# Attention over 32 images: the softmax denominators inverted in a compact layout, the ends of query chunks later in the order

### What is the reference?

```python
h = _rmsnorm(x, ln1_w)
q, k, v = h @ wq.T, h @ wk.T, h @ wv.T        # q and k are turned by cos and sin
scores = jnp.einsum('bhtd,bhsd->bhts', q, k) / jnp.sqrt(jnp.float32(HD))
scores = jnp.where(causal[None, None], scores, jnp.float32(-1e+30))
att = jax.nn.softmax(scores, axis=-1)
y = jnp.einsum('bhts,bhsd->bhtd', att, v).transpose(0, 2, 1, 3).reshape(Bx, Tx, Cx)
x = x + y @ wo.T
```

### Which lines change?

It makes six edits. The matmul that spreads the denominators and the two wide reciprocals are gone. In their place a transfer brings the four rows of denominators of a chunk (384 columns each) into a tile of 128 partitions by 12 columns, VectorE inverts that tile, a second transfer stores it to a scratch tensor in HBM, and a third loads it back with every row repeated 32 times. There are two buffers `unnormed`. The multiply and the output matmul of a chunk come at later places of the order (for the third chunk, in the turn of the next image), and the turns of queries and keys have new places. The SyncE queue issues its transfers in a new order. And an engine does no step that belongs to an image beyond the last.

```diff
...
+LAGGING = ("invert", "norm", "output")
+END_OF_CHUNK = {1: [("invert", 2)], 4: [("norm", 2)], 5: [("output", 2), ("invert", 0)], 8: [("norm", 0)],
+                9: [("output", 0)], 11: [("invert", 1)], 14: [("norm", 1)], 15: [("output", 1)]}
+TURN_AT = {3: 0, 6: 1, 7: 2, 10: 3, 12: 4, 13: 5}
...
-    for x in later:
-        order += x
-    turns_left = [("turn", c) for c in range(turns, 6)]
-    return order + [("values", x) for x in after[N_SETS]] + [("gather", 2)] + turns_left + [
-        ("denominators", 2), ("project_v", 0), ("norm", 2), ("output", 2)]
+    return order + [("values", x) for x in after[N_SETS]] + [("gather", 2), ("project_v", 0)]
...
+def owner(image, kind, x):
+
+    if kind in LAGGING:
+        return image - 1 if x == 2 else image
+    return image + {"max": 1, "shift": 1, "shift_rows": 1, "project_v": 2, "turn": 3}.get(kind, 0)
+
+
+def image_steps(image, images):
+
+    return [(kind, x) for kind, x in ORDER if 0 <= owner(image, kind, x) < images]
+
+
...
+        unnormed = [sb(f"unnormed{k}", 384) for k in range(2)]
+        recip, y = sb("recip", 384), sb("y", 384)
+        den, den_recip = sb("den", 384 // 32), sb("den_recip", 384 // 32)
...
+            def turn_denominators(m, c):
+
+                n = m.times(3, c)
+                sp.wait_ge(unnormed_ready, START + n + 1)
+                sp.dma_start(den[:, :], unnormed[n % 2][HD:P:32, :]).then_inc(den_loaded, 16)
+                rows_dram = dram["recip"].tensor
+                sp.wait_ge(inverted, START + n + 1)
+                sp.dma_start(bass.AP(rows_dram, 0, [[12, P], [1, 12]]), den_recip[:, :]).then_inc(recip_stored, 16)
+                sp.wait_ge(recip_stored, START + 16 * (n + 1))
+                if n > 0:
+                    sp.wait_ge(y_ready, START + n)
+                sp.dma_start(recip[:, :], bass.AP(rows_dram, 0, [[384, NH], [0, 32], [1, 384]])).then_inc(recip_loaded, 16)
+
+            def store_x2(m):
+                sp.wait_ge(shared_read, START + use(m, "output", 2))
+                sp.dma_start(bass.AP(dram["x2"].tensor, m.times(D * TP), [[TP, D], [1, TP]]), x2[0:D, :])\
+                  .then_inc(x2_stored, 16)
+                i, k = divmod(m.number, 2)
+                sp.dma_start(bass.AP(dram["x2"].tensor, (images + k) * D * TP + i, [[TP, D], [1, 1]]),
+                             x2[0:D, L:T], allow_slow_non_contiguous=True).then_inc(x2_stored, 16)
+
...
-                    sp.wait_ge(shared_read, START + now.times(len(SHARED), PROLOGUE_SHARED))
-                    load_z(soon)
-                    load_hn(last)
-                    copy_biased(soon)
-
-                    sp.wait_ge(max_scores, START + soon.times(N_MAX))
-                    sp.wait_ge(biased_loaded[later.slot], START + later.of_slot(16))
-                    lay_out_split(later)
-                    place_shift(soon, use(now, ("shift_rows", 0)))
-
-                    sp.wait_ge(shared_read, START + use(now, ("output", 2)))
-                    sp.dma_start(bass.AP(dram["x2"].tensor, now.times(D * TP), [[TP, D], [1, TP]]), x2[0:D, :])\
-                      .then_inc(x2_stored, 16)
-                    sp.dma_start(bass.AP(dram["x2"].tensor, (images + k) * D * TP + i, [[TP, D], [1, 1]]),
-                                 x2[0:D, L:T], allow_slow_non_contiguous=True).then_inc(x2_stored, 16)
+                    if last.number < images:
+                        sp.wait_ge(v_ready, START + now.times(1, 2))
+                        sp.wait_ge(shared_read, START + use(soon, "turn", 5))
+                        load_hn(last)
+                    if soon.number < images:
+                        sp.wait_ge(scores, START + now.times(2 * N_SETS))
+                        copy_biased(soon)
+                    if now.number > 0:
+                        earlier = turn_images(i, k - 1)[0]
+                        turn_denominators(earlier, 2)
+                        store_x2(earlier)
+                        if soon.number < images:
+                            load_z(soon)
+                    else:
+                        load_z(soon)
+                    turn_denominators(now, 0)
+                    if later.number < images:
+                        lay_out_split(later)
+                    turn_denominators(now, 1)
+                    if soon.number < images:
+                        place_shift(soon, use(soon, "shift_rows", 0))
+            final = Image(images // 2 - 1, 1)
+            turn_denominators(final, 2)
+            store_x2(final)
...
+            def end_of_chunk(m, kind, c):
+                n, w = m.times(3, c), Q_CHUNKS[c][1] - Q_CHUNKS[c][0]
+                if kind == "invert":
+                    dve.wait_ge(den_loaded, START + 16 * (n + 1))
+                    if n > 0:
+                        dve.wait_ge(recip_stored, START + 16 * n)
+                    dve.reciprocal(den_recip[:, :], den[:, :]).then_inc(inverted, 1)
+                elif kind == "norm":
+                    dve.wait_ge(recip_loaded, START + 16 * (n + 1))
+                    dve.wait_ge(unnormed_ready, START + n + 1)
+                    dve.tensor_tensor(y[:, 0:w], unnormed[n % 2][:, 0:w], recip[:, 0:w], ALU.mult).then_inc(y_ready, 1)
+                else:
+                    lo, hi = Q_CHUNKS[c]
+                    dve.wait_ge(shared_ready, START + use(m, kind, c))
+                    if c == 0:
+                        dve.wait_ge(z_loaded[m.slot], START + m.of_slot(16, 16))
+                        dve.wait_ge(x2_stored, START + m.times(32))
+                    dve.tensor_tensor(x2[0:D, lo:hi], z[m.slot][0:D, lo:hi], shared[0:D, 0:hi - lo], ALU.add)\
+                       .then_inc(shared_read, 1)
...
-                        elif kind == "denominators":
-                            w = Q_CHUNKS[x][1] - Q_CHUNKS[x][0]
-                            dve.wait_ge(shared_ready, START + use(now, (kind, x)))
-
-                            dve.wait_ge(y_ready, START + now.times(3, x))
-
-                            dve.reciprocal(recip[:, 0:w // 2], shared[:, 0:w // 2]).then_inc(recip_ready, 1)
-                        elif kind == "norm":
-                            w = Q_CHUNKS[x][1] - Q_CHUNKS[x][0]
-                            dve.reciprocal(recip[:, w // 2:w], shared[:, w // 2:w]).then_inc(shared_read, 1)
-
-                            dve.wait_ge(shared_read, START + use(now, ("denominators", x)))
-                            dve.wait_ge(recip_ready, START + now.times(3, x + 1))
-                            dve.wait_ge(unnormed_ready, START + now.times(3, x + 1))
-                            dve.tensor_tensor(y[:, 0:w], unnormed[:, 0:w], recip[:, 0:w], ALU.mult)\
-                               .then_inc(y_ready, 1)
-                        elif kind == "output":
-                            lo, hi = Q_CHUNKS[x]
-                            dve.wait_ge(shared_ready, START + use(now, (kind, x)))
-                            if x == 0:
-                                dve.wait_ge(z_loaded[now.slot], START + now.of_slot(16, 16))
-                                dve.wait_ge(x2_stored, START + now.times(32))
-                            dve.tensor_tensor(x2[0:D, lo:hi], z[now.slot][0:D, lo:hi], shared[0:D, 0:hi - lo], ALU.add)\
-                               .then_inc(shared_read, 1)
+                        elif kind in LAGGING:
+                            end_of_chunk(turn_images(i, k - 1)[0] if x == 2 else now, kind, x)
+            for kind in LAGGING:
+                end_of_chunk(Image(images // 2 - 1, 1), kind, 2)
...
-                        elif kind == "denominators":
-                            w = Q_CHUNKS[x][1] - Q_CHUNKS[x][0]
-                            pe.wait_ge(unnormed_ready, START + now.times(3, x + 1))
-                            pe.wait_ge(shared_read, START + at - 1)
-                            pe.matmul(shared[:, 0:w], chip.const(C_DEN), unnormed[:, 0:w], start=True, stop=True)\
-                              .then_inc(shared_ready, 1)
+                            turn_shift(soon, use(soon, kind, x))
                         elif kind == "output":
-                            w = Q_CHUNKS[x][1] - Q_CHUNKS[x][0]
-                            pe.wait_ge(y_ready, START + now.times(3, x + 1))
-                            pe.wait_ge(shared_read, START + at - 1)
-                            pe.matmul(shared[0:D, 0:w], chip.o_w[:, :], y[:, 0:w], start=True, stop=True)\
-                              .then_inc(shared_ready, 1)
+                            output(turn_images(i, k - 1)[0] if x == 2 else now, x)
+            output(Image(images // 2 - 1, 1), 2)
```

More of the change, by code:

```diff
@@ L926, in value_turns @@
     return turns
+LAGGING = ("invert", "norm", "output")
+END_OF_CHUNK = {1: [("invert", 2)], 4: [("norm", 2)], 5: [("output", 2), ("invert", 0)], 8: [("norm", 0)],
+                9: [("output", 0)], 11: [("invert", 1)], 14: [("norm", 1)], 15: [("output", 1)]}
+TURN_AT = {3: 0, 6: 1, 7: 2, 10: 3, 12: 4, 13: 5}
```

(96 more changed lines are left out.)

### Where does the old version spend its time?

How to read it: one execution, slowest core, us unless ns; L and a number is a source line. 1 busy time by engine, 2 the same in 40 slices (tenths; PEclk the granted TensorE clock), 3 DMA queues, 4 the chain that set the end, 5 groups by cost and what they waited for, 6 DMA issues and landing times. The chain is left out here.

```text
span 3800.7 us, 50188 instructions
## 1 busy us (share of the span) xinstructions
PE 3140.5 (83%) x18724; PEld 1407.5 (37%) x18724; DVE 2517.8 (66%) x3970; ACT 1752.6 (46%) x2747; POOL 672.3 (18%) x404
## 2 busy tenths in 40 slices
PE   6873337888888888888888886999999999999998
PEld 2321113444444444444444442333333333333333
DVE  3884434777767776777777675666666666666666
ACT  4653540444434444434444343555555555555554
POOL 0000003122221222211222211122222122122221
PEclk8986665999999999999999997999999999999999
DMA  3216754344433444333444333000001000000110
GB/s 116 87 61 170 188 144 86 54 80 81 80 63 62 79 81 78 71 65 70 80 81 81 68 58 68 23 23 23 23 23 28 26 23 23 23 23 23 29 31 12
DMA packets 87741, 238.30 MB, mean 63 GB/s; under 512 B 24704, under 2 KB 24704, under 8 KB 84204
## 3 DMA queue, kind: packets, MB, share of 16 engines
q1 hardware_dynamic: 87212, 233.66, 27.9%
q10 hardware_dynamic: 288, 1.44, 0.1%
HBM read 105.25 MB, written 81.87 MB: 49 GB/s over the span
## 5 line engine op out<-in xcount | busy, mean ns | idle before, releaser
L1270 DVE TENSOR_REDUCE a_maxima<-psum 128x1 f32<-128x512 f32 (+4 forms) x1353 | 822.6, 643 | 312.0 <-PE psum L1382 160.7
L1226 ACT ACTIVATE a_probs<-psum 128x516 f32<-128x516 f32 (+5 forms) x1152 | 628.1, 596 | 816.9 <-PE psum L1405 426.1
L1720 ACT ACTIVATE e_gate<-psum,unscale 128x512 f32<-128x512 f32 (+2 forms) x712 | 486.2, 686 | 602.3 <-PE psum L1962 592.5
L1962 PE MATMUL psum<-e_halves,w 128*128 128x512 f16 (+2 forms) x2846 | 726.7, 381 | 19.0 <-ACT e_gate L1720 19.0
L1855 DVE SCALAR_TENSOR_TENSOR e_hidden<-psum,unscale,e_gate 128x512 f32<-128x512 f32 (+2 forms) x711 | 528.1, 745 | 258.9 <-PE psum L1962 192.4
L1378 PE MATMUL psum<-a_split 96*128 96x512 bf16 (+3 forms) x1584 | 471.7, 341 | 104.4 <-DVE a_maxima L1270 92.8
L1962 PEld LDWEIGHTS psum<-e_halves,w 128*128 128x128 f16 (+2 forms) x2846 | 287.2, 107 | 501.9 <-issue 216.9
L1405 PE MATMUL psum<-a_biased 99*128 99x258 bf16 (+5 forms) x2304 | 418.2, 279 | 24.4 <-ACT a_probs L1226 17.6
L1972 PE MATMUL psum<-e_hidden,late 128*64 128x512 f32 (+1 forms) x1048 | 344.8, 629 | 62.9 <-DVE e_hidden L1855 62.5
L1177 POOL TENSOR_TENSOR a_qk<-a_by_cos,a_by_sin 96x1026 f32<-96x1026 f32 x34 | 80.2, 2358 | 1340.7 <-DVE a_x L1332 1284.5
L1423 PE MATMUL psum<-a_probs,a_values 128*32 128x258 f32 (+4 forms) x4608 | 311.3, 387 | 0.0
(11 more groups left out here) (231 smaller groups left out, 3832.6 us busy)
## 6 DMA issues: line engine op xcount, KB each, us to landing
a_biased<-a_split SPq DMA_DIRECT2D x33, 1154.2 KB, 9.6
a_split<-scratch_parts SPq DMA_DIRECT2D x204, 128.2 KB, 4.7
scratch_parts<-a_parts SPq DMA_DIRECT2D x34, 577.1 KB, 3.6
a_split<-scratch_parts SPq DMA_DIRECT2D x204, 64.1 KB, 5.0
a_hn<-scratch_hn SPq DMA_DIRECT2D x35, 256.5 KB, 5.9
e_x<-scratch_x SPq DMA_DIRECT2D x17, 513.0 KB, 4.3
e_h<-scratch_h SPq DMA_DIRECT2D x17, 513.0 KB, 5.1
a_z<-scratch_z SPq DMA_DIRECT2D x33, 256.5 KB, 4.7
```

The costliest lines, as they stand in the source:

```text
L1226: act.activation(pr[(2 * x + half) % RING][0:keys, :, 0:n], psum[0:keys, b:b + 2, 0:n], ACT.Exp, scale=HD ** -0.5)\
L1270: dve.tensor_reduce(to, got, AX_X, ALU.max).then_inc(max_taken, 1)
L1720: act.activation(gate[y % GATE_RING][0:held, :], bank[A_BANKS[y % 2]][0:held, :], ACT.Silu, scale=chip.unscale[0:held, 0:1]).then_inc(gate ...
L1962: ins = pe.matmul(to[0:held, :], weights[:, at:at + held], cut(halves[slot][b], c), start=part == 0, stop=part == 1)
```

### What were the times without the change?

| | |
|---|---|
| median of three runs | 3799.0 us (3797.8 to 3802.45) |
| the profiled execution, its own time | 3802.52 us |
| its span in the profile | 3800.7 us |
| busy over the span | TensorE 83%, VectorE 66%, ScalarE 46%, GpSimd 18% |
| mean granted clock of TensorE | 0.935 |
| one image's stretch, 1500 to 1552 us: busy | TensorE 44.36 us, VectorE 38.58 us, ScalarE 21.37 us, GpSimd 10.50 us, clock 1.00 |
| copies of the first chunk to `unnormed` in two successive images | at 1506.85 and 1558.02 us, 51.2 us apart |
| reciprocals of the denominators, first and last | 668.0 and 2327.1 us |
| first transfer of the feed-forward stage's inputs after the attention | 2337.89 us |

### What did the forecast say?

It took the attention stage, with TensorE nearly full (44.4 of 52 us), as the bound: net 2 us per image, 31 times, about 60 us, plus 27 us at the end, 3799 - 60 - 27 = 3712 us; 8 in 10 between 3655 and 3780.

### Did it help?

Change in run time: +10.4%.

After the change the kernel takes 4195.16 us (median of four runs, 4187.2 to 4200.46), before it 3798.4 us beside it: 1.104 times as long, 95% interval 1.1021 to 1.106. The profiled execution took 4193.52 us, with a span of 4191.7 us in the profile. The forecast had been 3712 us.

The account below looks back on a forecast made before the run.

Parts of the forecast that it names:

- half of the waits for maxima: Attention: TensorE waits 2.8 us per image on VectorE for maxima; removing reciprocals was to save half, 1.4 us.
- two small waits: Attention, around an image's last chunk: both waits go, making with the other savings about 5 us per image.
- shift rows that arrive late: Image boundary: it gets shorter, so shift rows, placed by two transfers in a row, come about 1 us late.
- I take 2 us per image: Attention: loss given back as VectorE waits in order at inversions for loads queued on SyncE behind large transfers.
- adverse case: Three inversions: VectorE waits about 4 us, TensorE loses 2.5 us at each; kernel about 3819 us; slower given 0.10.
- the stated range: Whole kernel: 8 in 10 between 3655 and 3780 us.
- of the three loads it named two: SyncE queue: last chunk's load behind the 1154 KB copy, 9.6 us to land; first's behind store of x, 3.4 us.
- 27 us for work no longer done on images that do not exist: Kernel's end: maxima 20 us, turns and projections some 10 us, less about 4 us for exposed transfers; taken as 27 us.

### Why was the prediction wrong?

The main cause of the 397 us by which the kernel became slower (3798 to 4195 us) is the in-order wait for the three small transfers of each chunk (the load of the denominators, the store of their inverses, the repeated load of these); the second is GpSimd's split of queries and keys into parts, which now runs beside VectorE's split of the shifts. With the three transfers taken out the kernel fell from 4195 to 3848 us; with GpSimd alone moved back to the boundary between two images it fell to 3992 us; with both it took 3694 us. The two do not quite add up (347 + 203 = 550 against 501 us), and they touch each other: with the load of the denominators alone left out (3932 us) the casts in VectorE's split of the shifts were short again, 182 ns, without a change on GpSimd.

**What was right.** The forecast's gain was 5 us per image (2.6 us of TensorE for the denominator matmuls, 1.4 us for half of the waits for maxima, which shorter work on VectorE would save, and two small waits), less 1 us for shift rows that arrive late at a shorter boundary. With both mechanisms off, an image took 49.3 us against 52.3 us: 3.0 us where 4 had been taken. It was also right about where the loads would stand, behind the copy of 1154 KB and behind the store of x, and that VectorE would wait in order.

**The step that failed: "I take 2 us per image" for these waits.** The waits of VectorE before the inversions are 269.4 us in the change, 8.4 us per image, and what the transfers cost is more: with them left out an image took 54.6 us in place of 65.3, which is 10.7 us. The forecast had an adverse case, 4 us of wait at each of three inversions and 7.5 us lost on TensorE where 2 had been taken, and gave it 3819 us. That sum has a slip: 5.5 us more than forecast is 3.5 us per image more than before, not 1.5, so its own terms give 3799 + 31 x 3.5 - 27, about 3880 us. This is outside the stated range, and still 315 us under the measured time. Its waits (12 us per image) were larger than the 8.4 measured; what TensorE loses by them was too small.

One missing piece is the granted clock. The forecast counted a gap on TensorE once. In the image looked at in the change's trace, the waits of TensorE are each followed by a stretch at the lower level: 2.09 us of work in 4 us, then a clock of 0.57; 0.89 us of work, then 0.58; and 0.50 for the 8 us after the gap at the end of the image. TensorE's busy time per image rose from 44.7 us (1393.1 us in the 1630 us from 680 us on, per 52.3 us) to 50.0 us (1540.0 in 2010 us, per 65.3 us) while 2.6 us of matmuls had been taken away: 7.9 us of the same work done more slowly. Its idle time rose from 7.6 to 15.3 us. 7.9 + 7.7 - 2.6 is the 13.0 us by which an image got longer, so about half of the loss, of both mechanisms together, is the clock. The Trainium skill, in "TensorE: Matmul & The Clock Gate", section "A second HAM failure mode: psum-queue depth-cycling", tells of a kernel whose TensorE pauses between groups of matmuls and pays for the clock's changes between the bursts. This trace agrees: waits of 1.91 and 2.94 us were followed by a clock of 0.57 and 0.58, and the granted clock from 680 to 2690 us is 0.83. In the kernel before, with 7.6 us of idle time per image, it was 0.98.

**The store and the repeated load were not costed at all.** The forecast priced, within an image, the load of the denominators alone, and of the three loads it named two. With that load left out the kernel still took 3932 us, since the store and the repeated load of the inverses take their turn in the same queue. With GpSimd moved back as well (3912 us), the store of the second chunk, behind the loads of queries and keys, landed in 4.6 instead of 1.4 us, and VectorE stood 3.1 us at the multiply; taking these two transfers out as well brought another 218 us. That is also why the load, put on ScalarE's own queue, was waited for 1.6 us per image in place of 8.4 and yet left the kernel at 3981 us: the wait for the repeated load rose from 24.8 to 120.2 us.

**A mechanism that was missed: the sixth turn moved, and GpSimd with it.** The forecast did not weigh the new places of the turns of queries and keys. GpSimd starts its 11.3 us split behind the sixth turn. Before, this was at the end of an image, and the split ran beside reductions and multiplies that read PSUM. Now it runs beside VectorE's work between SBUF tiles: the cast of 33 columns takes 2.03 us in the median instead of 0.18, the subtraction before it 2.06 instead of 0.20, the multiply of the second chunk 1.73 us in the image looked at where 0.55 is usual. TensorE waits for these at the end of each image, 148.4 us for the shift parts over the kernel where it was 49.0. The Trainium skill says this in "SBUF — State Buffer", section "SBUF: two separate sides": one pair of ports is shared, and a GpSimd operation or a VectorE operation of certain kinds (a two-port mode, or two inputs in SBUF beside a GpSimd operation that reads SBUF) holds it for a whole instruction, while the other fully blocks. The trace agrees to a tenth of a microsecond: the cast ended at 1558.63 us and GpSimd's operation at 1558.58 us. Moving GpSimd's start alone was worth 203 us.

**The end of the kernel.** The forecast took 27 us for work no longer done on images that do not exist: 20 us for the last image's maxima and some 10 for turns and projections, less 4 us for the last chunk's exposed transfers. The last image took 49.6 us, 2.7 us less than an image before. The work is gone, but with it all that could hide the transfers: in the last image VectorE idles 4.6, 3.6, 4.0 and 6.5 us before inversions and 5.5 to 6.5 us before multiplies. With the transfers left out and GpSimd moved back the last image took 36.5 us, 16 us less than before, so most of the gain was there and 13 us of it were used up, chiefly by the transfers of all three chunks standing exposed and not of the last alone.

### What carries over to other kernels?

A transfer that an engine waits for in order is priced from its place in the issuing queue, by what is issued ahead of it, and every link of its chain is priced (load, store, load back), not the first alone. If an edit that removes one link leaves part of the time, look whether the wait has moved to the next link, and whether the edit has moved another collision away too: a difference between two runs belongs to one mechanism only when the rows of the other have stayed. Here the slow stretch behind the gaps cost about as much as the gaps themselves, so gaps should be counted with the clock rows beside them. And when a step moves, look for the other engines that start behind it: here a turn moved from the end of the image to step 13 of 18 took an eleven-microsecond GpSimd job with it, into the one place where VectorE works between SBUF tiles.

### What did the runs show of the hardware?

- In the image looked at, a 6 KB transfer issued behind a copy of 1154 KB on the same queue arrived 7.4 us after its issue, behind twelve loads of queries and keys (64 and 128 KB each) 6.3 us, behind the store of x and the load of z (257 KB each) 3.6 us; on an empty queue a store of the same size took 1.4 us in the median. Issued from ScalarE's queue it was waited for 1.6 us per image in place of 8.4; whether the other queue or the earlier issue did this, the run does not tell.
- The granted clock fell to its lower level behind short waits of TensorE. In the change, waits of 1.91 and 2.94 us were followed by 4 us at 0.57 and 0.58, and one of 3.91 us by 12 us at 0.54 (1560 to 1572 us). In the kernel before, the longest wait for maxima is 1.0 us and the one for the shift parts 1.5 us, and the clock stayed at 1.00 over the 52 us from 1500 us on.
- A VectorE cast of 33 columns (0.18 us) took 2.03 us in the median while GpSimd worked between SBUF tiles. Reductions out of PSUM were not slowed: in the kernel before, their median is 677 ns while GpSimd ran (1549.8 to 1561 us) and 681 ns while it did not (1515 to 1545 us).
